# When the rows of a tile are fetched: the table FETCH on ScalarE's queue in a gated cross-attention and mixture-of-experts block

## The chip, the cores and the metric

One core of a Trainium2 chip. The metric is the device time of one execution in microseconds, lower is better. The hardware profiler records the kernel's engines: PE (TensorE, matrix products), ACT (ScalarE), DVE (VectorE), POOL (GpSimd) and SP (SyncE, which only issues transfers here), and 16 DMA engines that all queues share.

## What is computed

The input x has 4 x 256 rows of 256 channels. A gated mixing term comes first, then a gated mixture of experts with 32 experts of width 176, six of them for each row, and one shared expert of width 352:

```python
x = x + tanh(g_xattn[0]) * xattn(ctx_512, layernorm(x), W, b)
x = x + tanh(g_ffn[0]) * ffn(layernorm(x), ...)

# ffn, with T = 1024 rows, E = 32, TOPK = 6, 4 of 8 groups of experts allowed
scores = sigmoid(xf @ w_router)
combine = zeros((T, E)); combine[t, topk_idx] = topk_w
g = einsum('th,ehm->etm', xf, gate_w)
u = einsum('th,ehm->etm', xf, up_w)
eo = einsum('etm,emh->eth', silu(g) * u, down_w)
routed = einsum('te,eth->th', combine, eo)
shared = silu(xf @ sh_gate_w) * (xf @ sh_up_w) @ sh_down_w
return routed + shared
```

The kernel does not compute all 32 experts for all rows. It sorts the 6144 pairs of row and expert by expert and computes only those.

## The kernel before

**First part, to about 70 us.** SP loads the inputs and starts on the expert weights (eight groups of three transfers of 704 KB). The engines compute the mixing term, the normalised rows, the router and the choice of experts, and the shared expert. The 1024 rows lie in eight blocks of 128 (`J = 8`).

**Placing the rows.** For each of 48 combinations of block and choice, GpSimd issues one indirect DMA (`place`, line 401) that scatters 128 rows, each with its 32 weights and its index (289 numbers), into a buffer in HBM, `rows_dram`, where each expert has its own region. The semaphore `s_placed` counts three stages: the first half of the rows placed, all placed, and the unused places filled with zeros (`guard` on SP, line 313, eight transfers of 289 KB). Each tile needs one of these stages, given in the table `tiles`.

**The loop over tiles.** A tile is 128 consecutive rows of one expert's region. This input has 64 tiles, computed in four rounds of `ROUND = 16`. Each tile t goes through these steps:

- a fetch of its 128 rows from `rows_dram` into one of eight buffers (`load`, line 258). Four buffers are tiles named xg, four are pieces of the tile rows, so the trace shows either name as the destination;
- on PE, the transposing of the rows into pX (`transpose_x`, line 691), gate and up product into pG (line 697), transposing of h into pH (line 705), down product into pY (line 711). PE's order is: transpose tile t+2, gate and up of t+1, h of t, down of t-1;
- on ACT, turn t: copy of the transposed rows of t+2 (line 512), silu of t+1 (line 517), then a fetch if the table has one for this turn, then y of t-1, scaled by the weight of each row (`scale_y`, line 526);
- on DVE, turn t: copy of h (line 1028), gate (line 1024) and `take` of t+1 (lines 1034, 1037), which reads weights and indices out of the fetched rows and counts `s_taken`;
- on POOL, `add` (line 413): an indirect DMA that adds the 128 rows of y to a sum in HBM. There are two sums; even tiles go into one, odd tiles into the other. An add waits until the add before it into the same sum has landed, and until ACT has written the y.

The result y of tile t lies in one of 16 buffers by t mod 16: the first eight are slices of xnT, then scores, chosen, key and mark, and the last four are pieces of rows. POOL's program holds the 48 scatters first and the adds behind them.

```python
def load(eng, t, s, all_placed=False):
    v = eng.value_load(tiles[1:2, bass.ds(t, 1)], ...)
    at = v >> 2
    if not all_placed:
        eng.wait_ge(s_placed, (v & 3) + 1)
    if not known or t >= XRING:
        eng.wait_ge(s_xT, t - (XRING - 1))
        eng.wait_ge(s_taken, t - (XRING - 1))
    eng.dma_start(xg[s % XRING], rows_dram[bass.ds(at, P), :])
```

(Abridged.) With `XRING = 8`, the fetch of tile t reuses the buffer of tile t-8, so it waits until that tile is transposed and taken.

**Who fetches.** ACT fetches tiles 0 to 3 and SP tiles 4 to 7 before the loop. ACT fetches tiles 8 to 31 in its turns: `FETCH[t]` in line 56 is the turn in which tile t is fetched, and line 551 hands each turn its fetches. SP fetches tiles 32 to 63 in its own loop, as soon as all is placed and the buffer is free. At the end SP waits for all adds, loads the two sums (line 340), DVE adds them to xs, and SP writes the output (line 344).

```python
for i in range(2):
    for s in range(ROUND):
        turn(i, s, left=2 * ROUND, old=i, fetch=[n for n in FETCH if FETCH[n] == i * ROUND + s])
```

DMA queues in the profile: q0 carries what POOL issues, q1 what SP issues, q10 what ACT issues.

Of the kernel before, what the change touches and what calls it, by code (L numbers as in the profile page):

```python
# [19 lines left out]
ROUND = 16  # L20
XRING = 8
# [7 lines left out]
def gated_xattn_moe(nc, x, ctx, g_xattn, g_ffn, w_adj, b_adj, w_router, corr_bias, gate_w, up_w, down_w,  # L29
# [23 lines left out]
    REST = 16 * (J - JH) * TOPK  # L53
    BATCH = E // 8

    FETCH = {t: t - XRING + (t > XRING) for t in range(XRING, 2 * ROUND)}
    SEGS = 3

    SOON = E - BATCH
# [10 lines left out]
    with ExitStack() as stack:  # L70
# [168 lines left out]
        def load_last(eng):  # L239

            return eng.value_load(last_i[0:1, 0:1], min_val=LEAST - 1, max_val=ROUNDS - 2) + 1
# [197 lines left out]
        def _(act):  # L439
# [96 lines left out]
            def turn(i, s, left=ROUND, old=2, fetch=()):  # L536
                t = i * ROUND + s
                if left > 2:
                    copy_xT(t + 2, s % 2)
                if left > 1:  # L540
                    silu(t + 1, (s + 1) % 2)
                for n in fetch:
                    load(act, n, n % ROUND)
                if s:
                    scale_y(t - 1, s - 1, old > 0, i)
                elif old:
                    scale_y(t - 1, ROUND - 1, old > 1, i - 1)
# [4 lines that stand above are left out]
            last = load_last(act)  # L552
# [549 lines left out]
```

## Time and profile before

| | |
|---|---|
| device time, median of three runs | 279.45 us (277.23 to 281.16) |
| device time of the profiled execution | 277.23 us |
| its span in the profile | 275.4 us |
| busy PE, ACT, DVE, POOL | 221.5, 86.2, 123.2, 157.8 us |
| granted TensorE clock, mean | 0.89 of full |
| moved by DMA | 52.84 MB, 192 GB/s |

Busy time says which engine works most, not which one sets the end. An engine can be busy for 80% of the span and still be ahead of the work that ends last. The times in the profile count from the start of the span.

### The profile page before, as it was taken

The numbers are of one execution on the slowest core, as the hardware profiler recorded it, in microseconds if no ns is written. First come the engines' busy times: TensorE is split into PE (matmuls) and PEld (weight loads), VectorE is DVE, ScalarE is ACT, GpSimd is POOL, SyncE is SP. The second block draws the span as 40 slices with busy tenths as digits, with TensorE's granted clock in tenths as the row PEclk, the third lists the DMA queues.
The fourth block names the chain that finished last, engine by engine and source line by source line (L and its number), as shares of the span: only waits on it lengthen the run. The fifth ranks groups of instructions, "written<-read, shape, count | busy, mean of one in ns | idle before, by whom it ended". The sixth has DMA issues, their size and how long they took to land.

```text
span 275.4 us, 5125 instructions
## 1 busy us (share of the span) xinstructions
PE 221.5 (80%) x1055; PEld 173.7 (63%) x1056; DVE 123.2 (45%) x517; ACT 86.2 (31%) x237; POOL 157.8 (57%) x145
## 2 busy tenths in 40 slices
PE   7929989977059999999999999999999999920000
PEld 6918778855026777777777777777777777710000
DVE  3577988895003433444344444443444444410025
ACT  3234421110013344334444444434443444310000
POOL 6034577777777341564466765756756665756610
PEclk9775999997658999999999999999999999985555
DMA  5899999999999998999778777666766665554488
GB/s 151 249 273 258 349 316 301 298 302 313 306 374 303 304 273 235 226 199 221 170 103 165 110 114 122 108 103 114 121 103 125 103 101 58 53 61 51 51 201 287
DMA packets 41854, 52.84 MB, mean 192 GB/s; under 512 B 5576, under 2 KB 36648, under 8 KB 41832
## 3 DMA queue, kind: packets, MB, share of 16 engines
q1 hardware_dynamic: 25080, 30.59, 39.7%
q0 software_dynamic: 12128, 17.86, 35.3%
q10 hardware_dynamic: 4624, 4.15, 5.9%
q8 instruction: 8, 0.13, 0.2%
q14 instruction: 14, 0.11, 0.1%
HBM read 31.31 MB, written 21.27 MB: 191 GB/s over the span
## 4 chain that ended last, share of the span: by engine, by line
PE 66%; DMA 15%; DVE 7%; issue 3%; POOL 2%; ACTq 2%; ACT 1%; SPq 1%; POOLq 0%
PE pG L697 28%; PE pY L711 20%; PE pX L691 5%; PE pH L705 5%; PE pG L635 5%; DMA xg<-rows_dram 3%; DMA sum_dram<-rows,idx 3%; DMA badj<-in_L_xattn_b_dram 3%; DMA rows_dram<-rows,row_i 2%; PE pY L646 2%; DMA wgu<-sum_dram 2%; POOL rows_dram L401 1%; DMA sum_dram<-xnT,idx 1%; DMA sum_dram<-chosen,idx 1%; SPq L340 1%
## 5 line engine op out<-in xcount | busy, mean ns | idle before, releaser
L697 PE MATMUL pG<-wgu,sdown 128*128 x256 | 88.7, 470 | 0.5 <-ACT sdown L512 0.5
L413 POOL DMA_INDIRECT sum_dram<-xnT,idx x32 | 49.6, 1550 | 39.2 <-DMA sum_dram<-xnT,idx 14.8
L711 PE MATMUL pY<-wd,sup 88*128 x256 | 65.9, 379 | 0.0
L401 POOL DMA_INDIRECT rows_dram<-rows,row_i x48 | 47.1, 981 | 19.8 <-issue 13.8
L1028 DVE COPY sup<-pH 88x256 f32<-88x256 f32 x64 | 26.9, 420 | 64.4 <-PE pH L705 64.4
L697 PEld LDWEIGHTS pG<-wgu,sdown 128*128 128x128 f32 x256 | 45.0, 196 | 15.2 <-issue 1.9
L711 PEld LDWEIGHTS pY<-wd,sup 88*128 88x128 f32 x256 | 43.5, 190 | 3.9 <-issue 0.4
L413 POOL DMA_INDIRECT sum_dram<-rows,idx x16 | 24.8, 1547 | 14.0 <-issue 6.1
L517 ACT ACTIVATE sgate<-pG 128x176 f32<-128x176 f32 x64 | 20.3, 318 | 33.7 <-PE pG L697 33.5
L512 ACT ACTIVATE sdown<-pX 128x256 f32<-128x256 f32 x64 | 24.2, 377 | 21.0 <-PE pX L691 18.9
L705 PEld LDWEIGHTS pH<-ident,sgate 128*88 128x88 f32 x128 | 20.5, 161 | 15.5 <-DVE sgate L1024 0.3
L526 ACT ACTIVATE xnT<-pY,wt 128x256 f32<-128x256 f32 x32 | 15.2, 474 | 30.2 <-PE pY L711 12.9
L705 PE MATMUL pH<-ident,sgate 128*88 128x128 f32 x128 | 24.5, 273 | 0.0
L1024 DVE TENSOR_TENSOR sgate<-sgate,pG 128x176 f32<-128x176 f32 x64 | 20.7, 324 | 6.2 <-ACT sgate L517 6.1
L691 PE MATMUL pX<-ident,xg 128*128 128x128 f32 x64 | 13.3, 291 | 10.2 <-DMA xg<-rows_dram 10.2
L691 PEld LDWEIGHTS pX<-ident,xg 128*128 128x128 f32 x64 | 12.3, 197 | 12.9 <-issue 9.7
L1034 DVE COPY wt<-xg 128x1 f32 x32 | 4.9, 154 | 21.5 <-issue 13.2
L635 PE MATMUL pG<-xnT,sgate 128*128 128x256 f32 (+1 forms) x48 | 13.8, 413 | 0.3 <-DVE wgu L926 0.3
L1066 DVE TENSOR_TENSOR xs<-xs,wgu 128x512 f32<-128x512 f32 x4 | 2.7, 692 | 25.3 <-DMA wgu<-sum_dram 25.3
L691 PEld LDWEIGHTS pX<-ident,rows 128*128 128x128 f32 x64 | 12.5, 195 | 1.5
L646 PE MATMUL pY<-sdown,wgu 128*128 128x256 f32 (+1 forms) x48 | 12.8, 423 | 0.6 <-DVE wgu L926 0.6
L635 PE MATMUL pG<-xnT,sup 128*128 128x256 f32 (+1 forms) x48 | 13.2, 400 | 0.0
(166 smaller groups left out, 240.0 us busy)
## 6 DMA issues: line engine op xcount, KB each, us to landing
wd<-in_L_ffn_down_w_dram SPq DMA_DIRECT2D x8, 704.0 KB
wgu<-in_L_ffn_gate_w_dram SPq DMA_DIRECT2D x8, 704.0 KB
wgu<-in_L_ffn_up_w_dram SPq DMA_DIRECT2D x8, 704.0 KB
rows<-rows_dram SPq DMA_DIRECT2D x20, 144.5 KB, 2.5
xg<-rows_dram ACTq DMA_DIRECT2D x16, 144.5 KB, 5.8
rows_dram<-zeros SPq DMA_DIRECT2D x8, 289.0 KB, 4.7
xg<-rows_dram SPq DMA_DIRECT2D x16, 144.5 KB, 2.6
sum_dram<-zeros POOLq DMA_DIRECT2D x2, 1152.0 KB, 13.1
```

Source lines behind the costliest of these rows:

```text
L401: pool.indirect_dma_start(rows_dram[:, :], bass.IndirectOffsetOnAxis(ap=row_i[:, j, k:k + 1], axis=0), rows[:, j, :], None).then_inc(done, 16)
L413: pool.indirect_dma_start(sums_dram[INTO[s]][:, :], bass.IndirectOffsetOnAxis(ap=idx[:, s:s + 1], axis=0), y[s], None, compute_op=ALU.add) ...
L512: nc.scalar.activation(xT[:, par, :, :].rearrange("p k t -> p (k t)"), pX[par][:, 0:K * P], ACT.Copy).then_inc(s_xTc, 1)
L517: nc.scalar.activation(sg[:, par, :], pG[par][:, 0:M], ACT.Silu).then_inc(s_silu, 1)
L635: ins = nc.tensor.matmul(pG[u % 2][0:m, i * GROUP * P:(i + 1) * GROUP * P], w[:, k, c], xnT[:, k, b * GROUP * P:(b + 1) * GROUP * P], star ...
L646: ins = nc.tensor.matmul(pY[j % 2][:, 0:H], sh[0:m, b % 2, i, (j % GROUP) * P:(j % GROUP + 1) * P], sdown[0:m, i, :], start=(i == 0), stop ...
L691: ins = nc.tensor.transpose(pX[par][:, k * P:(k + 1) * P], xg[s][:, 0:H].rearrange("t (p k) -> t k p", k=K)[:, k, :], ident[:, :])
L697: ins = nc.tensor.matmul(pG[par][:, 0:2 * M].rearrange("t (g m) -> t g m", g=2), xT[:, par, k, :], wgu[:, bass.ds(e, 1), :, k, :].rearrang ...
L705: ins = nc.tensor.transpose(pH[par][0:MI, i * P:(i + 1) * P], h[:, par, :].rearrange("t (p i) -> t i p", i=I)[:, i, :], ident[:, :])
L711: ins = nc.tensor.matmul(pY[par][:, 0:H], hT[0:MI, par, i, :], wd[:, bass.ds(e, 1), i, :], start=(i == 0), stop=(i == I - 1))
L1024: V.tensor_tensor(h[:, par, :], sg[:, par, :], pG[par][:, M:2 * M], ALU.mult).then_inc(s_h, 1)
L1028: V.tensor_copy(hT[0:MI, par, :, :].rearrange("p i t -> p (i t)"), pH[par][0:MI, 0:I * P]).then_inc(s_hTc, 1)
```

## The change

Only the table FETCH is different. A fetch stays the same piece of ACT's program, but stands in another turn.

```diff
-    FETCH = {t: t - XRING + (t > XRING) for t in range(XRING, 2 * ROUND)}
+
+    CLOSE, WIDE = 4, 6
+    FETCH = {XRING: 0} | {t: t - CLOSE for t in range(XRING + 1, ROUND + 1)}
+    FETCH |= {t: max(t - WIDE, ROUND - CLOSE + (t - ROUND) // 2) for t in range(ROUND + 1, 2 * ROUND)}
```

| tile | turn before | turn now |
|---|---|---|
| 8 | 0 | 0 |
| 9, 10, ... 16 | 2, 3, ... 9 | 5, 6, ... 12 |
| 17 | 10 | 12 |
| 18, 19 | 11, 12 | 13, 13 |
| 20, 21, ... 31 | 13, 14, ... 24 | 14, 15, ... 25 |

Three lines are added above the rest of the function, so a line of before stands three lines lower in the changed kernel.

The first place is ACT's program at turns 2 and 3, which begin with the copy of pX into sdown. `TENSOR_LOAD tiles` to `DMA` is one fetch. This is the kernel before, with tile 9's fetch and tile 10's:

```order
L512 ACTIVATE sdown<-pX 128x256 [waits s_xT]
L517 ACTIVATE sgate<-pG 128x176 [waits s_gu]
L245 TENSOR_LOAD tiles
L245 ISA x2
L249 REGISTER_ALU x2
L258 ISA [waits s_placed,s_taken,s_xT]
L258 DMA xg<-rows_dram 128x289
L526 ACTIVATE xnT<-pY,wt 128x256 [waits s_taken,s_y]
L512 ACTIVATE sdown<-pX 128x256 [waits s_xT]
L517 ACTIVATE sgate<-pG 128x176 [waits s_gu]
L245 TENSOR_LOAD tiles
L245 ISA x2
```

The same engine from the same turn 2 on in the changed kernel, up to the fetch of tile 9 in turn 5:

```order
L515 ACTIVATE sdown<-pX 128x256 [waits s_xT]
L520 ACTIVATE sgate<-pG 128x176 [waits s_gu]
L529 ACTIVATE xnT<-pY,wt 128x256 [waits s_taken,s_y]
L515 ACTIVATE sdown<-pX 128x256 [waits s_xT]
L520 ACTIVATE sgate<-pG 128x176 [waits s_gu]
L529 ACTIVATE xnT<-pY,wt 128x256 [waits s_taken,s_y]
L515 ACTIVATE sdown<-pX 128x256 [waits s_xT]
L520 ACTIVATE sgate<-pG 128x176 [waits s_gu]
L529 ACTIVATE xnT<-pY,wt 128x256 [waits s_taken,s_y]
L515 ACTIVATE sdown<-pX 128x256 [waits s_xT]
L520 ACTIVATE sgate<-pG 128x176 [waits s_gu]
L248 TENSOR_LOAD tiles
```

Turns 2, 3 and 4 are without a fetch, and the first one, of tile 9, stands behind the silu of turn 5.

The second place is ACT's turn 12 in the changed kernel, from its silu to its y, which goes into mark:

```order
L520 ACTIVATE sgate<-pG 128x176 [waits s_gu]
L248 TENSOR_LOAD tiles
L248 ISA x2
L252 REGISTER_ALU x2
L261 ISA [waits s_placed,s_taken,s_xT]
L261 DMA xg<-rows_dram 128x289
L248 TENSOR_LOAD tiles
L248 ISA x2
L252 REGISTER_ALU x2
L261 ISA [waits s_placed,s_taken,s_xT]
L261 DMA xg<-rows_dram 128x289
L529 ACTIVATE mark<-pY,wt 128x256 [waits s_taken,s_y]
```

Two fetches, tiles 16 and 17, stand in one turn ahead of one y, where every turn before had at most one.

## Rows read from the trace of the kernel before

**Rows 1.** The page's part 4: the chain's shares of the span, by engine

```profile
PE 66%; DMA 15%; DVE 7%; issue 3%; POOL 2%; ACTq 2%; ACT 1%; SPq 1%; POOLq 0%
```

**Rows 2.** The chain in order of time, 225 to 276 us: start, length, what

```profile
241.88 0.48 ACT rows L526
...
242.51 3.87 DMA sum_dram<-xnT,idx
```

**Rows 3.** Timeline of POOL (start, length, operation, idle before), 50 to 276 us

```profile
98.89 1.61 POOL L413 DMA_INDIRECT sum_dram<-xnT,idx  x1 [6.40 <-DMA rows_dram<-rows,row_i]
...
109.14 1.55 POOL L413 DMA_INDIRECT sum_dram<-xnT,idx  x1 [6.75 <-DMA sum_dram<-xnT,idx]
...
147.45 1.55 POOL L413 DMA_INDIRECT sum_dram<-xnT,idx  x1 [0.73 <-ACT xnT L526]
...
254.31 1.55 POOL L413 DMA_INDIRECT sum_dram<-rows,idx  x1 [0.94 <-issue]
...
261.03 1.55 POOL L413 DMA_INDIRECT sum_dram<-rows,idx  x1 [0.58 <-issue]
```

**Rows 4.** Timeline of ACT, 80 to 244 us, asked in two stretches

```profile
90.74 0.34 ACTq L258 DMA_DIRECT2D xg<-rows_dram  x1
...
98.20 0.34 ACTq L258 DMA_DIRECT2D rows<-rows_dram  x1
...
129.42 0.47 ACT L526 ACTIVATE xnT<-pY,wt 128x256 f32<-128x256 f32 x1 [1.28 <-PE pX L691]
...
238.40 0.47 ACT L526 ACTIVATE rows<-pY,wt 128x256 f32<-128x256 f32 x1 [0.77 <-PE pY L711]
```

**Rows 5.** Timeline of PE, 66 to 130 us

```profile
80.52 2.71 PE L697 MATMUL pG<-wgu,sdown 128*128 x4 [0.48 <-ACT sdown L512]
...
95.60 0.39 PE L691 MATMUL pX<-ident,rows 128*128 128x128 f32 x2
...
98.32 1.35 PE L697 MATMUL pG<-wgu,sdown 128*128 x4
...
100.59 0.39 PE L691 MATMUL pX<-ident,xg 128*128 128x128 f32 x2
...
125.77 0.39 PE L691 MATMUL pX<-ident,xg 128*128 128x128 f32 x2
```

**Rows 6.** DMA queues and issues (size, median us to landing), 60 to 65 us

```profile
rows_dram<-rows,row_i POOLq DMA_INDIRECT x5, 6.1
```

**Rows 7.** DMA queues and issues (size, median us to landing), 88 to 99 us

```profile
q10 hardware_dynamic: 473, 0.49, 15.8%
...
xg<-rows_dram ACTq DMA_DIRECT2D x3, 144.5 KB, 6.9
...
rows_dram<-rows,row_i POOLq DMA_INDIRECT x4, 6.8
```

**Rows 8.** DMA queues and issues (size, median us to landing), 99 to 110 us

```profile
q0 software_dynamic: 288, 0.26, 15.0%
...
xg<-rows_dram ACTq DMA_DIRECT2D x1, 144.5 KB, 4.9
sum_dram<-xnT,idx POOLq DMA_INDIRECT x3, 9.2
```

**Rows 9.** DMA queues and issues (size, median us to landing), 110 to 120 us

```profile
xg<-rows_dram ACTq DMA_DIRECT2D x3, 144.5 KB, 3.4
...
sum_dram<-xnT,idx POOLq DMA_INDIRECT x4, 4.7
```

**Rows 10.** DMA queues and issues (size, median us to landing), 120 to 130 us

```profile
rows<-rows_dram ACTq DMA_DIRECT2D x3, 144.5 KB, 4.6
```

**Rows 11.** Busy time by stretch, granted TensorE clock (PEclk), DMA share

```profile
61.80:65.20 3.40, 2.00 (x9) 1.69 (x10) 2.94 (x11) 0.00 (x0) 2.48 (x4) 0.89 1.03 338
65.20:68.60 3.40, 3.26 (x9) 2.24 (x7) 0.58 (x2) 0.00 (x0) 2.49 (x3) 0.61 0.84 290
100.60:125.80 25.20, 25.20 (x122) 19.55 (x121) 10.00 (x40) 10.44 (x30) 10.87 (x7) 1.00 0.98 222
```

## The prediction

> **What bounds the kernel now.** I read the page first and then the engine whose last instruction ends the work, because the two disagree. The page's chain gives TensorE 66% of the span [rows 1], and a reader who stops there expects every stall of TensorE to lengthen the run one for one. The chain in order of time shows why that is wrong. It leaves TensorE through ACT's y of the tile at 241.88 us and goes on to the add of 242.51 us [rows 2]. The add of 242.51 is an add from xnT, and y[0] to y[7] are the slices of xnT. Of the 16 y buffers the first eight are in xnT, four in other tiles, and the last four in rows. So the add of 242.51 is that of tile 55, the last from xnT, while ACT at 241.88 is writing the y of tile 62, one of the last four. The two events only happen to stand 0.15 us apart (241.88 + 0.48 to 242.51). The add of tile 55 waited for another add, not for TensorE.
>
> GpSimd's own timeline confirms it. The add of tile 0 is issued at 98.89, that of tile 16 at 147.45, that of tile 60 at 254.31 and the last, tile 63, at 261.03 [rows 3]. ACT wrote the y of tile 16 at 129.42 and that of tile 60 at 238.40 [rows 4]. From tile 0 on the adds run behind; they are two chains (even and odd tiles, one for each sum), where each add waits until the one before it in its chain has landed. The last loads of the sums and the output come behind the add of 261.03. **The bound from 98.89 on is the chain of adds.** TensorE, busy without a gap at full clock (25.20 us of 25.20 in the stretch 100.60 to 125.80, granted clock 1.00 [rows 11]), is the second bound, and its distance is the room that decides this case. It is smallest near the end: tile 60's y is ready at 238.40 + 0.47, an add could follow 0.15 later, and it is issued at 254.31. **Room: 254.31 - 239.02 = 15.3 us.** At tile 16 it is 147.45 - 130.04 = 17.4.
>
> The pace of the adds has two parts. Tiles 0 to 16 take 147.45 - 98.89 = 48.56 us, 3.04 a tile; tiles 16 to 63 take 261.03 - 147.45 = 113.58 us for 47, 2.42 a tile [rows 3]. The first part is slow because DMAs are slow there: an add lands after 9.2 us in 99 to 110 us and after 4.7 in 110 to 120 [rows 8, 9], against 3.87 at 242.51 [rows 2]. The DMA engines are busy 98% of that stretch [rows 11].
>
> **The change, part by part.** Nothing is added or removed: ACT issues the same 24 fetches (tiles 8 to 31), each of the same five groups of instructions, later in its program. Tile 8 stays. Tiles 9 to 16 move from turn t-7 to turn t-4, tiles 17 and 18 to five turns ahead, tiles 19 to 31 to six. SP's fetches from tile 32 on wait for the tile eight before them, as now.
>
> *First effect, TensorE has to wait for rows.* The fetch in turn 5 is issued at 98.20 [rows 4], 2.6 us behind the transposing of tile 7 at 95.60 [rows 5]. In turn 5 now stands tile 9, which TensorE wants at 100.59 [rows 5]. It was issued at 90.74 [rows 4], a lead of 9.9 us that becomes 2.4. Landing took 6.9 us there [rows 7], so TensorE waits. In general the fetch of tile n leaves 2.6 us behind the transposing of n-2. With T for the start of a transposing and L for the landing, T(n) is the later of T(n-1) + 2.5 and T(n-2) + 2.6 + L. A period of TensorE is 2.495 us (95.60 to 100.59 is two of them), so any L over 2.4 us costs. With L = 6.9, 6.0, 4.9, 3.4 and then 4.6 while the zeros are written (6.0 is a value that I put between 6.9 and 4.9; the others are [rows 7 to 10]): T(9) = 98.20 + 6.9 = 105.1; T(10) = 107.6; T(11) = 105.1 + 2.6 + 4.9 = 112.6; T(12) = 115.1; T(13) = 112.6 + 7.2 = 119.8; T(14) = 122.3; T(15) = 127.0; T(16) = 129.5. Tile 17 is issued in the same turn as 16, 1 us later (the length of one fetch on ACT): 122.3 + 2.6 + 1.0 + 4.6 gives 130.5, so T(17) = 132.0, and from here the lead is enough again: T(19) = 137.0. It was 125.77 [rows 5]. **TensorE's lag at full clock: 11.2 us.** The two doubled turns, 12 and 13, put 1 us more on ACT each, of which half may reach TensorE; I take this as inside the bound below.
>
> The clock can add to that. The stretch 61.80 to 65.20 had TensorE busy 2.00 of 3.40 us and the following one was granted 0.61, a mixture of the two levels, 2.4 and 1.2 GHz [rows 11]. At 1.2 GHz a pair of tiles' first product took 2.71 us for four matmuls, at 2.4 GHz 1.35 [rows 5], so a tile costs about 5.0 instead of 2.5. In the stalled stretch of the recursion TensorE is busy 2.5 of 3.6 us, 69%, somewhat more than the 59% which was followed by a fall. The first wait, 100.6 + 2.5 down to 105.1, is near certain to bring one. If one tile in ten stood at the low level the lag would be 13.7; I take **13.5 us**, since landing hides part of a slow tile. Lower bound 7: L at 3.4 throughout, which gives (2.6 + 3.4 - 5.0) x 4 pairs = 4, and the first wait of 4.5 less what overlaps. Upper bound: the first wait and ten tiles at the low level, 4.5 + 10 x 2.5 = 29.5.
>
> The Trainium skill, TensorE: Matmul & The Clock Gate, section HAM oscillation, says that waits for DMA between short pieces of work let the clock fall again and again, so that the pieces themselves run cold. By that rule the upper bound is the outcome; what it would do to the time here is the second rival below.
>
> *Second effect, the chain of adds meets fewer other DMAs.* ACT's queue had 15.8% of the engines in 88 to 99 us [rows 7], all of it the fetches that now leave that stretch. What it did to the row scatters is visible: they landed after 6.1 us at 60 to 65 [rows 6], before ACT fetched, and after 6.8 here [rows 7]. The last scatter releases the first add, so 0.7 us. The first pair of adds took 9.2 to land [rows 8]; with ACT's fetches half as dense, an eighth of the engines less in its way, I take 9% of it, 0.8. The remaining seven pairs until 147.45 wait 4.7 each and see fetches every 3.6 us instead of every 2.5; 3% of 4.7, 0.14, makes 1.0. **Sum 2.5 us.** Bounds: nothing at all, and the whole excess over the undisturbed pace, 48.56 - 16 x 2.42 = 9.9, plus 0.7.
>
> The Trainium skill, DMA: Bandwidth & Descriptors, section Queues, rings and completion order, says that each DMA engine goes round the queues that have work, a packet at a time. By that rule the adds' queue would move from one turn in three to one in two while ACT's is empty and the first landing would fall from 9.2 to about 6; by it the sum would be some 5 us. The scatters, which fell by a tenth only, speak against so much.
>
> *The two together.* The adds end earlier by the second effect as long as TensorE's lag stays below the room. The change of the time is the larger of -2.5 and (lag - 15.3): with 13.5 that is -1.8. The lag has just about used the room up, so the gain is cut from 2.5 to 1.8. The profiled execution took 277.23 us (span 275.4 and 1.8 around it); it is also the lowest of the three, the median being 279.45. I take the difference from the median: 279.45 - 1.8 = **277.6 us**. Runs lie from 277.23 to 281.16, 0.6 to 0.8% from the median, and 2% is 5.6 us.
>
> **Rivals.**
>
> *TensorE is the bound after all.* If the page's chain were right as it stands, the lag of 11 to 13.5 us would go straight into the time: 291 to 293 us. Against it stands the add of tile 60 at 254.31, 15 us behind its y. I give it no chance apart from the next one.
>
> *The clock falls and the lag outruns the room (slower).* The mechanism is the same wait for rows, in turns 5 to 12, and each tile that follows it at 1.2 GHz. It decides from a lag of 15.3 us on: from there every microsecond of lag is one of time, and 2% slower needs 20.9, the first wait and seven tiles at the low level over the landing waits. At the upper bound of 29.5 it gives +14.2, 293.7 us; three to five slow tiles more than I assumed give +3 to +8, 282 to 287. For it: 69% busy is near the 59% that was followed by a fall. Against it: a tile at the low level keeps TensorE busy without a gap, and landing then hides.
>
> *The adds run free (faster).* If ACT's fetches are what slows the early adds, the sum is 5 to 10 us and the time 270 to 275, provided that the lag stays under 15.3 less the gain, 5 to 10 us, which the recursion at full clock already exceeds. It needs landings near 3.5 us from tile 10 on; fewer fetches in flight could bring them.
>
> *Nothing changes* within noise, the fetches being a fifth of the traffic beside weights and zeros: 279.5. This lies in the same range as the forecast.
>
> **How the numbers follow.** The forecast with its neighbours (-3.5 to +2): 0.66, with the case without an effect in it. Lag beyond the room by 2 to 5.6 us: 0.06. Beyond that: 0.15. Adds free: 0.13, nearly all of it over 2% faster. So faster 0.13, same 0.72, slower 0.15. The range leaves out one in ten on each side: down into the free adds to 272.5, up into the slow clock to 285.
>
> **What would show it.** In the changed profile: TensorE idle before the transposing line (L694 there) with the fetch as releaser in some eight places between 100 and 135 us, 8 to 14 us in sum; tile 9 transposed near 105; tiles 17 on without such waits; the last TensorE matmul at 253 to 256 instead of 241.9; the first add near 98.2, the last near 259; adds of the last tiles released by ACT's y about as often as by an earlier add, the distance of tile 60 shrunk to a microsecond or so. If the distance is still over 8 us, the lag was overrated and the second effect alone sets the time. If the granted clock shows low stretches through 105 to 140 us and every add waits for its y up to the end, the slower rival holds. The forecast is wrong if landings grow as the fetches stand closer to the adds, for then both terms turn against it.

## The result, and the profile after

| | before | changed |
|---|---|---|
| device time, median | 279.19 us (277.23 to 281.16, 4 runs) | 288.73 us (287.89 to 289.43, 4 runs) |
| profiled execution, its span | 277.23, 275.4 us | 288.16, 286.3 us |
| ratio | | 1.034, 95% interval 1.026 to 1.042 |

The change makes the kernel slower by 3.4% in this comparison, some 9.5 us. The forecast was 277.6 us with a range to 285. The loss is not a fixed one: in a later comparison, on chip 8, the same kernel was only 0.9% slower. Medians here are of all runs, ratios of those near the fastest of each kernel, so the two can differ.

GpSimd's timeline after (start, length, operation, idle before) answers to [rows 3]: the adds of tiles 0, 2, 16, 60 and 63.

```profile
101.64 1.61 POOL L416 DMA_INDIRECT sum_dram<-xnT,idx  x1 [6.53 <-ACT xnT L529]
...
111.15 1.55 POOL L416 DMA_INDIRECT sum_dram<-xnT,idx  x1 [6.01 <-DMA sum_dram<-xnT,idx]
...
155.90 1.55 POOL L416 DMA_INDIRECT sum_dram<-xnT,idx  x1 [1.01 <-DMA sum_dram<-rows,idx]
...
265.61 1.55 POOL L416 DMA_INDIRECT sum_dram<-rows,idx  x1 [1.19 <-issue]
...
272.15 1.55 POOL L416 DMA_INDIRECT sum_dram<-rows,idx  x1 [0.49 <-issue]
```

ACT's timeline after answers to [rows 4]: the fetches of tiles 9, 11, 12 and 13, the y of tile 16 and, late, that of tile 60.

```profile
108.24 0.34 ACTq L261 DMA_DIRECT2D xg<-rows_dram  x1
...
119.64 0.34 ACTq L261 DMA_DIRECT2D xg<-rows_dram  x1
...
123.18 0.34 ACTq L261 DMA_DIRECT2D rows<-rows_dram  x1
...
127.68 0.34 ACTq L261 DMA_DIRECT2D rows<-rows_dram  x1
...
154.36 0.47 ACT L529 ACTIVATE xnT<-pY,wt 128x256 f32<-128x256 f32 x1 [1.16 <-PE pX L694]
...
263.78 0.47 ACT L529 ACTIVATE rows<-pY,wt 128x256 f32<-128x256 f32 x1 [0.77 <-PE pY L714]
```

Read the two together. The y of tile 16 ends at 154.83 and its add goes out at 155.90. The y of tile 60 ends at 264.25 and its add goes out at 265.61. The distance that was 17.4 and 15.3 us before (with 0.15 for the step between) is about 1 us. From tile 8 on the adds follow TensorE, and TensorE sets the end. The room of the prediction is used up entirely. The y of tile 60 is 25.4 us later than before (263.78 against 238.40), 25.4 less the room of 15.3 is 10.1, and with the 1.2 us by which the add still trails its y it is the 11.3 us between the adds of tile 60 (265.61 against 254.31).

TensorE's timeline shows where the 25.4 us come from. First the kernel before, the transposing of tile 8 (that of tile 19 is the last of [rows 5]):

```profile
98.09 0.39 PE L691 MATMUL pX<-ident,xg 128*128 128x128 f32 x2
```

Then the changed kernel. The rows are the transposing of tiles 4, 8 and 9, the products behind tile 9, then those around tile 11, and the transposing of tile 19.

```profile
95.23 0.70 PE L694 MATMUL pX<-ident,rows 128*128 128x128 f32 x2 [5.46 <-DMA rows<-rows_dram]
...
108.13 0.39 PE L694 MATMUL pX<-ident,xg 128*128 128x128 f32 x2
...
114.64 0.70 PE L694 MATMUL pX<-ident,xg 128*128 128x128 f32 x2 [3.86 <-DMA xg<-rows_dram]
115.60 2.71 PE L700 MATMUL pG<-wgu,sdown 128*128 x4 [0.25 <-issue]
...
123.07 0.44 PE L694 MATMUL pX<-ident,xg 128*128 128x128 f32 x2
124.41 1.45 PE L700 MATMUL pG<-wgu,sdown 128*128 x4 [0.90 <-ACT sdown L515]
...
151.27 0.39 PE L694 MATMUL pX<-ident,xg 128*128 128x128 f32 x2
```

**There are two parts.** From tile 8 to tile 19 TensorE takes 43.1 us (151.27 - 108.13) where it took 27.7 before: 15.5 us, the work of the change. But tile 8 itself is 10.0 us later than before (108.13 against 98.1), ahead of the first turn that the change touches. It begins with tile 4, which TensorE waits for until 95.23.

The windows view of the changed kernel (length, then busy time of PE, PEld, DVE, ACT and POOL, granted clock, DMA share, GB/s) splits the first part. It answers to the last line of [rows 11].

```profile
108.00:115.00 7.00, 3.14 (x16) 2.17 (x14) 1.46 (x7) 1.54 (x4) 3.10 (x2) 0.94 0.80 201
115.00:121.00 6.00, 5.75 (x15) 3.78 (x14) 1.00 (x4) 1.22 (x4) 2.48 (x2) 0.51 0.69 138
121.00:133.00 12.00, 8.58 (x36) 5.52 (x34) 3.01 (x12) 3.27 (x10) 5.25 (x4) 1.00 1.01 229
133.00:138.00 5.00, 4.51 (x13) 3.23 (x14) 1.00 (x4) 1.31 (x4) 1.55 (x1) 0.66 0.61 112
108.10:151.30 43.20, 34.46 (x134) 23.92 (x134) 11.16 (x45) 11.74 (x33) 18.75 (x13) 0.88 0.75 158
```

In 43.2 us TensorE is busy for 34.5 and idle for 8.7. The same eleven periods took 27.7 busy us before. So 8.7 us are waits, and the same work takes 6.8 us longer. Most of that is the clock: 0.51 granted right behind the first wait, 0.66 around tile 14. The mean of 0.88 over 43.2 us stands for some 5.2 us at most (0.12 x 43.2). The rest lies in stretches at full clock: 121 to 133 has 36 matmuls in 8.58 us, which take 7.4 at the pace of before (134 in 27.7 us). The pieces there stand behind short waits; why they are longer is not shown.

The second part is seen on SP. First SP's timeline of the changed kernel, then that of the kernel before: a weight transfer of group 5, and the fetches of tiles 4 to 7 behind it.

```profile
61.76 9.31 SPq L283 DMA_DIRECT2D wd<-in_L_ffn_down_w_dram  x1
...
80.08 6.96 SPq L261 DMA_DIRECT2D rows<-rows_dram  x4
```

```profile
56.23 7.27 SPq L280 DMA_DIRECT2D wd<-in_L_ffn_down_w_dram  x1
...
71.02 9.05 SPq L258 DMA_DIRECT2D rows<-rows_dram  x4
```

SP issues in order, and one issue of weights holds it for 9.31 us here, while the one just before it took 0.58. I read that as a full queue; no row shows how full the queue is. In this execution everything on SP is 5.5 us late at 61.76 and 9 us late at 80.08, so tile 4 is late. No instruction on SP, ACT or PE up to there differs between the kernels. Tile 4 was in time by little in the kernel before as well. TensorE's timeline of before_again, a second profile of it, has a short wait for that tile:

```profile
88.08 0.50 PE L691 MATMUL pX<-ident,rows 128*128 128x128 f32 x2 [0.81 <-DMA rows<-rows_dram]
```

### The profile page after: what moved, and what is told of

Same layout as the page of the kernel before. It is cut to its first block, busy times and chain, and to the rows that moved or that the text cites. A ratio compares the mean times of both kernels' runs of the same rounds, so it can differ in the third digit from the quotient of the medians.

```text
span 286.3 us, 5125 instructions
## 1 busy us (share of the span) xinstructions
PE 234.0 (82%) x1055; PEld 179.9 (63%) x1056; DVE 123.4 (43%) x517; ACT 86.7 (30%) x237; POOL 157.6 (55%) x145
## 4 chain that ended last, share of the span: by engine, by line
PE 51%; SPq 28%; DMA 14%; issue 3%; ACT 1%; ACTq 1%; DVE 0%; POOLq 0%
PE pG L700 25%; PE pY L714 17%; SPq L289 16%; SPq L283 8%; DMA rows<-rows_dram 7%; PE pX L694 5%; PE pH L708 4%; DMA xg<-rows_dram 3%; DMA sum_dram<-rows,idx 3%; DMA wgu<-sum_dram 2%; SPq L278 1%; SPq L343 1%; SPq L271 1%; DVE xs L1075 0%; ACT sgate L520 0%
## 5 line engine op out<-in xcount | busy, mean ns | idle before, releaser
L700 PE MATMUL pG<-wgu,sdown 128*128 x256 | 92.5, 486 | 3.6 <-ACT sdown L515 2.1
L416 POOL DMA_INDIRECT sum_dram<-xnT,idx x32 | 49.6, 1550 | 43.3 <-DMA sum_dram<-xnT,idx 24.7
L714 PE MATMUL pY<-wd,sup 88*128 x256 | 68.2, 390 | 0.0
L700 PEld LDWEIGHTS pG<-wgu,sdown 128*128 128x128 f32 x256 | 46.4, 202 | 20.3 <-issue 7.7
L714 PEld LDWEIGHTS pY<-wd,sup 88*128 88x128 f32 x256 | 45.1, 197 | 4.1 <-issue 0.2
L520 ACT ACTIVATE sgate<-pG 128x176 f32<-128x176 f32 x64 | 20.3, 317 | 44.3 <-PE pG L700 44.3
L708 PEld LDWEIGHTS pH<-ident,sgate 128*88 128x88 f32 x128 | 20.7, 162 | 16.8 <-issue 2.2
L708 PE MATMUL pH<-ident,sgate 128*88 128x128 f32 x128 | 25.3, 280 | 0.0
L694 PE MATMUL pX<-ident,xg 128*128 128x128 f32 x64 | 14.0, 304 | 13.0 <-DMA xg<-rows_dram 13.0
L529 ACT ACTIVATE xnT<-pY,wt 128x256 f32<-128x256 f32 x32 | 15.1, 473 | 30.3 <-PE pY L714 17.8
L694 PE MATMUL pX<-ident,rows 128*128 128x128 f32 x64 | 13.2, 289 | 7.4 <-DMA rows<-rows_dram 7.4
L694 PEld LDWEIGHTS pX<-ident,rows 128*128 128x128 f32 x64 | 12.4, 198 | 10.3 <-DMA rows<-rows_dram 8.6
L638 PE MATMUL pG<-xnT,sgate 128*128 128x256 f32 (+1 forms) x48 | 14.7, 434 | 0.0
## 6 DMA issues: line engine op xcount, KB each, us to landing
sum_dram<-zeros POOLq DMA_DIRECT2D x2, 1152.0 KB, 14.2
```

Of the source, the lines that this page charges most:

```text
L416: pool.indirect_dma_start(sums_dram[INTO[s]][:, :], bass.IndirectOffsetOnAxis(ap=idx[:, s:s + 1], axis=0), y[s], None, compute_op=ALU.add) ...
L638: ins = nc.tensor.matmul(pG[u % 2][0:m, i * GROUP * P:(i + 1) * GROUP * P], w[:, k, c], xnT[:, k, b * GROUP * P:(b + 1) * GROUP * P], star ...
L694: ins = nc.tensor.transpose(pX[par][:, k * P:(k + 1) * P], xg[s][:, 0:H].rearrange("t (p k) -> t k p", k=K)[:, k, :], ident[:, :])
L700: ins = nc.tensor.matmul(pG[par][:, 0:2 * M].rearrange("t (g m) -> t g m", g=2), xT[:, par, k, :], wgu[:, bass.ds(e, 1), :, k, :].rearrang ...
L708: ins = nc.tensor.transpose(pH[par][0:MI, i * P:(i + 1) * P], h[:, par, :].rearrange("t (p i) -> t i p", i=I)[:, i, :], ident[:, :])
L714: ins = nc.tensor.matmul(pY[par][:, 0:H], hT[0:MI, par, i, :], wd[:, bass.ds(e, 1), i, :], start=(i == 0), stop=(i == I - 1))
```

## The experiments

Times are medians, each with that of the kernel before on the same chip. T8, T19 are starts of transposing, Y60 and A60 the y and the add of tile 60 in the profiled execution, us. The experiments are named as in the expectations; "none" stands where the record has no ratio. Theory A, in the expectations, is that TensorE can already be late at tile 8, and that this uses up part of the room. Theory A' adds where it comes from, SP's late fetch of tiles 4 to 7, and that the room hides it in the kernel before.

| kernel | this | before | ratio (interval) | T8 | T19-T8 | Y60 | A60 | span |
|---|---|---|---|---|---|---|---|---|
| before, first profile | | 279.19 | | 98.1 | 27.7 | 238.4 | 254.3 | 275.4 |
| changed, first profile | 288.73 | 279.19 | 1.034 (1.026 to 1.042) | 108.1 | 43.1 | 263.8 | 265.6 | 286.3 |
| before_again | 278.61 | 280.0 | 0.995 (0.989 to 1.002) | 98.9 | 27.4 | 239.3 | 255.0 | 276.3 |
| close_only | 283.83 | 280.0 | 1.000 (0.990 to 1.010) | 99.2 | 44.3 | 256.0 | 257.8 | 279.0 |
| wide_only | 281.73 | 280.0 | none | 99.9 | 31.4 | 243.8 | 257.4 | 279.0 |
| pe_lag20 | 306.33 | 280.0 | 1.095 (1.085 to 1.104) | 97.1 | 66.3 | 275.9 | 277.7 | 298.3 |
| after_again | 286.45 | 281.88 | one run | 105.8 | 44.1 | 262.4 | 264.2 | 284.6 |
| ahead5_after | 278.25 | 281.88 | 0.992 (0.984 to 1.000) | 96.8 | 43.3 | 252.6 | 257.3 | 278.0 |
| sums4_before | 280.46 | 281.88 | 0.992 (0.981 to 1.003) | 111.2 | 27.6 | 251.8 | 253.6 | 277.6 |
| sums4_after | 292.82 | 281.88 | 1.043 (1.034 to 1.051) | 106.0 | 44.4 | 262.9 | 264.7 | 288.8 |
| after_third | 280.73 | 278.65 | 1.009 (1.001 to 1.018) | 106.0 | 42.2 | 260.7 | 262.6 | 284.0 |
| pe_lag16 | 286.3 | 278.65 | none | 103.3 | 44.3 | 260.2 | 262.0 | 283.7 |
| ahead5_before | 277.63 | 278.65 | 0.998 (0.989 to 1.007) | 95.0 | 38.7 | 246.4 | 260.0 | 280.4 |
| sums4_ahead5 | 282.13 | 278.65 | 1.016 (1.009 to 1.022) | 99.1 | 43.7 | 255.3 | 257.1 | 281.2 |
| act8_before | 277.13 | 278.15 | 0.992 (0.976 to 1.009) | 99.4 | 27.5 | 239.6 | 250.6 | 271.0 |
| act8_after | 277.25 | 278.15 | 0.999 (0.985 to 1.012) | 96.1 | 45.1 | 253.8 | 255.6 | 276.4 |
| act8_sums3 | 272.72 | 278.15 | 0.978 (0.965 to 0.991) | 97.8 | 38.4 | 249.3 | 251.2 | 273.0 |
| act8_lag10 | 279.41 | 278.15 | 1.011 (1.001 to 1.022) | 98.5 | 37.8 | 248.8 | 258.9 | 280.1 |

Single executions of the kernel before lie between 274.48 and 285.82 us over these chips, so a profile and the median of the same kernel can differ by several microseconds; a stretch of one timeline is compared with the same stretch of another, and the medians with medians.

**before_again.** No edit.

> The kernel before once more, unchanged, for a second profile. Theory A (the room was measured in the fastest execution): the add of tile 60 now follows its y by clearly less than 15.3 us, because tiles 4 to 8 are transposed some us later, as in the profile of the changed kernel (tile 8 at 108.1 against 98.1). Rival B (the changed kernel itself causes the later start): tile 8 is transposed near 98 again and the distance is 14 to 16 us. Time 277 to 281 us by both.

Tile 8 was transposed at 98.9 and the distance at tile 60 was 15.1 us (255.0 - 239.3 - 0.62). So the distance of 15.3 was not a chance value of the fastest execution, and this run went as its rival B said, not as theory A. An execution with a late tile 4 was caught only with other kernels.

**close_only** and **wide_only**, the two halves of the change.

```diff
+    FETCH |= {t: t - 4 for t in range(XRING + 1, ROUND + 1)}                                  # close_only
+    FETCH |= {t: max(t - 6, 12 + (t - ROUND) // 2) for t in range(ROUND + 1, 2 * ROUND)}      # wide_only
```

> Only the first half of the change: tiles 9 to 16 fetched in turn t-4, tiles 17 to 31 as before. Theory A: this half makes TensorE wait, so it carries nearly all of the loss: +6 to +10 us, TensorE losing 13 to 16 us between the transposing of tile 8 and of tile 19. Rival C (the loss comes from turns 12 and 13 with two fetches and from the shorter lead of tiles 17 on): +0 to +3 us.

> Only the second half of the change: tiles 17 to 31 as in the changed kernel, tiles 9 to 16 as before (turn t-7). Theory A: a lead of five to six turns covers landings of 3.4 to 4.6 us, so 0 (within 0.5%). Rival C: +5 us or more.

The first half alone has the whole stall: 44.3 us from tile 8 to 19. TensorE's and GpSimd's timelines of close_only show tile 9 (transposed at 106.67 after a wait) and the adds of tiles 60 and 61, the first 1.4 us behind the end of a y that starts at 256.00.

```profile
106.67 0.70 PE L692 MATMUL pX<-ident,xg 128*128 128x128 f32 x2 [4.87 <-DMA xg<-rows_dram]
```

```profile
257.83 1.55 POOL L414 DMA_INDIRECT sum_dram<-rows,idx  x1 [1.53 <-issue]
259.68 1.55 POOL L414 DMA_INDIRECT sum_dram<-rows,idx  x1 [0.30 <-issue]
```

The room was gone here too, but with tile 8 on time at 99.2 the span was only 279.0. The medians, 283.83 against 280.0 us, are 1.4% apart. The ratio is 1.000, but it rests on the three lowest of ten executions, which lie between 278.49 and 286.52. So this half can cost a few microseconds or nearly nothing, and the +6 to +10 us that I expected of it were not there (+3.8 in the median). The second half costs TensorE 4 us (31.4 against 27.4), more than the 0 expected, and the distance at tile 60 was still 13.0, so it was hidden; its four times, 276.39 to 285.64, say no more.

**pe_lag20** and **pe_lag16**: extra matmuls of 128 columns on TensorE behind the product of tile 8, with all transfers left as before (174 and 72 of them).

```diff
                         gate_up(t + 1, (s + 1) % 2, e_next)
+                    if first and s == 7:
+                        for _ in range(174):
+                            nc.tensor.matmul(pX[0][:, 256:384], ident[:, :], ident[:, :], start=True, stop=True)
```

> The kernel before with 174 extra matmuls of 128 columns on TensorE behind the gate and up product of tile 8 in turn 7, into an unused half of a PSUM bank; some 20 us of lag without any change of the transfers and without idle time, output unchanged. If the room is 15.3 us in a typical execution: +4 to +5 us. Theory A (typical room 5 to 8 us): +12 to +15 us. Rival: TensorE sets the end with no room: +20 us.

> The kernel before with 72 extra matmuls behind tile 8's product: by the 174 of the run before (38.7 us from tile 8 to 16 in excess of 20.1) this is 16 us of lag, as large as the one of the changed kernel, with the fetches where they were and TensorE never idle. Theory A': the same loss as in the changed kernel, +4 to +10 us. Rival (the change costs by its transfers, or by the clock behind the waits): less than half of that.

The 174 matmuls took 39 us, not 20: each float32 product stands in the trace as two MATMULs of 0.11 us, and I had counted one. The larger lag is the better measurement. ACT's and GpSimd's timelines of pe_lag20, the y of tile 60 and its add:

```profile
275.88 0.47 ACT L526 ACTIVATE rows<-pY,wt 128x256 f32<-128x256 f32 x1 [0.77 <-PE pY L711]
```

```profile
277.71 1.55 POOL L413 DMA_INDIRECT sum_dram<-rows,idx  x1 [1.53 <-issue]
```

38.9 us of lag between tiles 8 and 19 (66.3 - 27.4) lengthen the span by 22.0 against before_again (298.3 - 276.3). So 16.9 us were hidden, near the 15.3 of the profile (tile 8 was 1.8 us earlier here). The medians give somewhat less: 306.33 against 280.0, so 12.6 of the 38.9 were hidden. That settles that TensorE does not set the end before and that the room is real. pe_lag16 has the size of the change's lag, 16.9 us, with 0.3 us of waiting and a granted clock of 1.00 from tile 8 to 19. It took 286.3 against 278.65 us in the median (280.65 to 291.07). A lag alone, without waits for rows, is thus enough for a loss of several microseconds, but the size does not match the changed kernel's: after_third, on the same chip, lost 2.1 us. pe_lag16's fetch of tiles 4 to 7 shows the second part in a kernel that does not have the change. SP's timeline:

```profile
76.91 6.10 SPq L258 DMA_DIRECT2D rows<-rows_dram  x4
```

Those fetches go out 5.9 us later than in the first profile before (71.02), and tile 8 is transposed 5.2 us later.

**after_again** and **after_third**, the changed kernel on chips 1 and 8.

> The changed kernel once more, for a second profile. Both theories: 288 to 289 us, y of the last tiles directly ahead of their adds. Theory A: the transposing of tile 8 may lie anywhere from 98 to 108 us; its distance to that of tile 19 is 41 to 44 us, against 27.7 before.

> The changed kernel, timed on one chip together with the three below. Theory A' (a lag of some 16 us from the fetches in turns 5 to 12, plus 0 to 10 us from SP's late fetch of tiles 4 to 7, less a room of 15.3 us): +5 to +10 us against before, its spread from run to run following the start of tile 4.

All three profiles of the changed kernel agree in the first part, 42.2 to 44.1 us from tile 8 to 19, and in a late tile 8, 105.8 to 108.1. But after_third was 1.009 of before, +2.1 us in the median where theory A' had +5 to +10, and its three executions that were not profiled took 279.53 to 281.81 us, the profiled one 285.82. That the start of tile 4 differed between them is an inference. In the seven profiles in which the adds follow their y with two sums, the span is Y60 + 22.2 to 23.5; by that an execution of 279.6 us would have tile 8 at about 100, as close_only had.

Where the late start comes from stays open. Every profile of a kernel with the whole new table and SP's fetches as they were has tile 8 at 105.8 to 108.1 (sums4_after too), so the table itself is not excluded. Against it: nothing ahead of tile 8 differs in the program, and pe_lag16 and sums4_before, without the change, have it at 103.3 and 111.2. The four profiles of chip 12 have it at 97.1 to 99.9, those of chips 1 and 8 with these fetches at 103.3 to 111.2, so the chip may have a part in it.

**ahead5_after** and **ahead5_before**: one group of weights fewer ahead of the fetches of tiles 4 to 7.

```diff
-    AHEAD = 6
+    AHEAD = 5
```

> The changed kernel with one group of expert weights fewer ahead of SP's fetches of tiles 4 to 7 (AHEAD = 5 for 6), so that those fetches cannot stand behind a full queue. Theory A (lag gathered before tile 8 uses the room up): tile 4 is no longer waited for, the end comes 5 to 9 us earlier than in the changed kernel, +1 to +4 us to before. Rival (only the landings in turns 5 to 12 matter): no difference to the changed kernel, +9 us.

> The kernel before with AHEAD = 5, so that SP's fetches of tiles 4 to 7 stand ahead of the weights of group 5. Theory A': the late start of tile 4 is hidden by the room before, so only the slow executions gain: 0 to -4 us in the median, lowest time unchanged, narrower spread. Rival (the early stretch costs one for one before as well): -5 us or more.

The changed kernel goes from 286.45 (one run) to 278.25 us on that chip, 8.2 less; before took 281.88 there, and the interval touches 1.000, so it is not shown to be faster than before. I had expected it 1 to 4 us slower. Tile 8 came at 96.8. TensorE's lag of 15.9 us between tiles 8 and 19 was all there, and it no longer cost anything measurable. The kernel before gained nothing in the median, 277.63 against 278.65: a late tile 4 is hidden there, as theory A' said. It also got a new wait, for SP's signal that the weights of tile 9 are there. TensorE's timeline of ahead5_before:

```profile
109.05 2.71 PE L697 MATMUL pG<-wgu,sdown 128*128 x4 [8.65 <-SPq L264]
```

That is 8.65 us of waiting, and still the two fastest of the four executions took 276.36 and 276.37 us, against 276.16 for the fastest of before. This profile is of the slowest, 282.19.

**sums4_before**, **sums4_after** and **sums4_ahead5**: four sums in place of two.

```diff
-SUMS = 2
+SUMS = 4
-    INTO = [0, 1] * (ROUND // SUMS)
+    INTO = list(range(SUMS)) * (ROUND // SUMS)
```

> The kernel before with four sums in place of two, so that an add waits for the one four tiles earlier. If the chain of adds sets the end before, it runs at the pace of GpSimd's issue (1.85 us a tile) and catches up with TensorE: the last add moves from 261 to some 246 us, and two more sums to clear, load and add cost 4 to 7 us behind it: -6 to -11 us. If TensorE set the end, +4 to +7 us.

> The changed kernel with four sums. With the adds out of the way the waits of TensorE show in full. Theory A: 12 to 16 us slower than four sums on the kernel before, so +3 to +8 us to before. Rival (the change costs only through the adds): equal to four sums on the kernel before.

> The kernel before with both four sums and AHEAD = 5. With neither the chain of adds nor the late tile 4 in the way TensorE alone sets the end: y of tile 63 near 243, the last add near 246, 18.5 us behind it as in four sums on the kernel before: some 266 us, -12 to -15 us. Rival (four sums slow the loop or the start by their traffic): no better than AHEAD = 5 alone.

With four chains the adds follow their y from tile 1 on in sums4_before and from tile 8 on in all three kernels (within 1.4 us at tiles 8, 16 and 60), so it is the landing of the add before that spaces them in the kernel before. But the two gains that I expected, 6 to 11 and 12 to 15 us, did not come: the ratios are 0.992 and 1.016. Clearing two more sums takes DMA time early, and SP is later still. SP's and TensorE's timelines of sums4_before:

```profile
84.75 7.40 SPq L258 DMA_DIRECT2D rows<-rows_dram  x4
```

```profile
97.83 0.70 PE L691 MATMUL pX<-ident,rows 128*128 128x128 f32 x2 [10.67 <-DMA rows<-rows_dram]
```

Tile 8 came at 111.2, and the 15 us won at the adds were lost there and in the longer end (the last add stands 18.5 us before the end of the span, 14.4 before). In sums4_ahead5 TensorE waited 11.7 us for the signal that the weights are there instead. sums4_after against sums4_before is the cost of the change with no room at all: 292.82 against 280.46, 12.4 us. In the profiles it is 16.8 between tiles 8 and 19, less 5.2 by which tile 8 was later in sums4_before: 11.6, near the 11.2 between the spans. Against before it is +10.9, more than the +3 to +8 expected.

**act8_before**, **act8_after**, **act8_lag10** and **act8_sums3**: ACT, idle there while it waits for tile 0, fetches tiles 4 to 7 itself, so they do not stand behind the weights.

```diff
-            for t in range(XRING // 2, XRING):
-                load(sp, t, t)
...
-            for t in range(XRING // 2):
+            for t in range(XRING):
                 load(act, t, t)
```

(act8_lag10 has 45 extra matmuls besides, act8_sums3 three sums, `INTO = [s % SUMS for s in range(ROUND)]`.)

> The kernel before with tiles 4 to 7 fetched by ACT, directly behind its fetches of tiles 0 to 3, instead of by SP behind the weights. Theory A' (a late tile 4 is hidden by the room before): the same time as before within 1%, tile 8 transposed at 96 to 99 us in the profile, an add of tile 60 14 to 17 us behind its y. Rival (SP's late fetch costs before as well): -3 us or more.

> The changed kernel with the same edit. Theory A': tile 8 at 96 to 99, tile 19 some 43 us later, y of tile 60 near 254 to 256, and the end from the rule end of span = y of tile 60 + 22.6: 277 to 279 us of span, so 0 to +3 us to before, and no execution above +5. Rival (the 10 us between the chips come from somewhere else): +5 to +9 us in part of the runs.

> Tiles 4 to 7 fetched by ACT, the table FETCH of before, and 45 extra matmuls behind tile 8's product, 10 us of lag for TensorE. With a room of 14 to 15 us that is hidden: 0 (within 1%). Rival (typical room 5 us or less even with tile 4 in time): +5 us.

> Tiles 4 to 7 fetched by ACT, the table FETCH of before, and three sums in place of two. If the chain of adds sets the end of the kernel before: adds follow their y directly at the end, y of tile 60 near 239, last add 247 to 250, one sum more to load and add (some 2 us): 265 to 270 us, -9 to -13 us. Rival (the adds are bound by something else than the landing of the add before): -3 us at most.

With this edit the changed kernel is at 0.999 of before, and in the median equal to act8_before (277.25 and 277.13 us), although TensorE still loses 17.7 us between tiles 8 and 19. So with tile 4 in time no loss is measured. It is weaker proof than ahead5_after, as on this chip, 8, the unedited changed kernel had lost only 2.1 us. And the room is not fixed by tile 8 alone. ACT's and GpSimd's timelines of act8_before, the y and the add of tile 60:

```profile
239.60 0.47 ACT L524 ACTIVATE rows<-pY,wt 128x256 f32<-128x256 f32 x1 [0.77 <-PE pY L709]
```

```profile
250.56 1.55 POOL L411 DMA_INDIRECT sum_dram<-rows,idx  x1 [1.62 <-issue]
```

That is a room of 10.3 us, not the 14 to 17 expected, with tile 8 at 99.4: here the adds themselves were earlier, by 3.8 us against the first profile (250.56 against 254.31). Set beside act8_after, TensorE is 14.2 us later at tile 60 (17.7 less the 3.3 by which tile 8 was earlier) and the add 5.0, so this pair of profiled executions differs by some 5 us (spans 276.4 and 271.0) with tile 4 in time in both.

act8_lag10 had 10.3 us of lag (37.8 - 27.5), and its add of tile 60 still stood 9.4 us behind its y. ACT's and GpSimd's timelines of act8_lag10:

```profile
248.83 0.47 ACT L524 ACTIVATE rows<-pY,wt 128x256 f32<-128x256 f32 x1 [0.77 <-PE pY L709]
```

```profile
258.89 1.55 POOL L411 DMA_INDIRECT sum_dram<-rows,idx  x1 [1.67 <-issue]
```

So TensorE did not set the end there. But the ratio is 1.011 with an interval just above 1.000 (from 1.001), and 279.41 is 2.3 us above act8_before: the chain of adds ended at 265.31 in that profile, against 261.03. It was the same in wide_only and ahead5_before, the other two profiles with a lag inside the room: their last adds went out at 264.07 and 266.47, against 257.08, 261.03 and 261.52 in the three without a lag. So a lag inside the room may not be quite free; three profiles on each side do not settle it, and no run says why.

act8_sums3 is the fastest kernel here: 272.72 us, 2.2% below before (interval 0.9 to 3.5%), though only 5.4 us and not the 9 to 13 expected. It is also below act8_before (277.13). GpSimd's timeline of its last five adds, tiles 59 to 63:

```profile
248.08 1.55 POOL L411 DMA_INDIRECT sum_dram<-mark,idx  x1 [0.95 <-ACT mark L524]
251.15 1.55 POOL L411 DMA_INDIRECT sum_dram<-rows,idx  x1 [1.53 <-issue]
253.00 1.55 POOL L411 DMA_INDIRECT sum_dram<-rows,idx  x1 [0.30 <-issue]
254.85 1.55 POOL L411 DMA_INDIRECT sum_dram<-rows,idx  x1 [0.30 <-DMA sum_dram<-rows,idx]
256.70 1.55 POOL L411 DMA_INDIRECT sum_dram<-rows,idx  x1 [0.30 <-issue]
```

The last four leave 1.85 us apart, at the pace of issue, and that of tile 60 goes out 1.4 us behind its y (249.32 + 0.47), so the landing of an add no longer sets the end. TensorE waited 7.5 us for the weights of tile 9, the next thing to take away; that was not tried.

## Why the prediction was wrong

- **The bound, the chain of adds, and the room at tile 60: right for the execution that was profiled**, and for before_again (15.1). pe_lag20 hides 16.9 us by its profile, in act8_lag10 the add still stands 9.4 us behind its y, and four sums let the adds follow their y.
- **The step that failed is the term "lag - 15.3".** It takes the room of one execution as given and counts TensorE's lag only from tile 8 on; a later tile 8 stood in it at nothing. In the changed profile tile 8 came 10.0 us later (108.1 against 98.1), because tile 4 did, and used the same room. So 5.3 us were left: my lag of 13.5 gives +8.2, and with the 1.2 us by which the add still trails its y +9.4, near the measured 9.5. Without that lateness the measured lag of 15.5 would have given +0.2, inside the range. In the kernel before, a late tile 8 costs nothing, which is why nothing on its chain pointed to it: SP's fetch of tiles 4 to 7 had 7.27 us of issue of one weight transfer ahead of it, and tile 4 was in time by little. It was not that the room had been read in the fastest of the executions: before_again, near the median with 278.12 us, has the same room. Why tile 8 was late in every profile of the unedited changed kernel is open. That its lateness carries the loss is shown best by ahead5_after, 8.2 us against a single run.
- **TensorE's lag from the waits: right in kind, 15.5 us against 13.5.** It was made up otherwise. At full clock I had 11.2 us of waiting; it was 8.7. The clock was to add 2.3; slower work added 6.8, of which the granted clock accounts for at most 5.2. The skill's rule that I cited for the clock, that waits for DMA between short pieces of work let them run cold (Trainium skill, TensorE: Matmul & The Clock Gate, section HAM oscillation), agrees with the three low stretches behind waits (0.50 granted at 94 to 100 us, then the 0.51 and 0.66), though not with the bound of ten slow tiles. The "2.6 us behind the transposing of tile n-2" was also too short. The fetch of tile 13 left at 127.68, 4.6 us behind the transposing of tile 11 at 123.07, because the copy and product of tile 11 in between had lost their own lead (0.90 us of waiting for ACT at 124.41). The landing of tile 9 was shorter in exchange, about 6.4 against 6.9; that of tile 13 was not (4.7 against 4.6).
- **The faster adds: failed, 2.5 us expected, none seen.** The add of tile 0 went out at 101.64, 99.0 and 98.8 us in the three profiles of the changed kernel against 98.89 and 99.3 before. From the add of tile 0 to that of tile 4, ahead of those that wait for TensorE, they took 16.6, 17.1 and 17.2 us against 15.8 and 16.0: 0.6 to 1.4 us slower. The first ones did land sooner (8.6, 9.0 and 8.6 us in the median of 99 to 110 us, against 9.2 and 9.1), but from tile 2 to tile 4 the adds took 7.1 to 7.3 us against 5.6 and 5.9. The step from a scatter landing of 6.1 against 6.8 us to a gain was read from too few landings. The estimate by the skill's rule of queues in turn (Trainium skill, DMA: Bandwidth & Descriptors, section Queues, rings and completion order), some 5 us, was further off.
- **The rival that held** is the slower one, a lag beyond the room from turns 5 to 12. It had 0.21, too little. Its sum was also too low: three to five slow tiles more than the one assumed in the 13.5 give +5.7 to +10.7, 285 to 290 us, and not +3 to +8, 282 to 287. What decided was less the clock, which I had named, than the lag already there at tile 8, which I had not.

## What to carry to other kernels

A slack read between two engines is that of one execution: ask what else can vary ahead of the point where it is read, and read it in a second profile. Here one kernel's slack held in two profiles (15.3 and 15.1) and was still gone in the changed kernel's. Work that is hidden in the same slack, here a fetch of rows behind the issue of weights, costs nothing until a second delay joins it, so the costs are to be added before the room is subtracted. And a lead shorter than one landing can cost more than the waits themselves: here 8.7 us of waits came with 6.8 us of slower work.

## What the runs showed of the hardware

The issue of one 704 KB weight transfer held SP for 0.58 us in one place and 9.31 us in the next (changed kernel, at 61.06 and 61.76), and earlier in the same trace for 13.15 us (at 23.11). In the stretch from 0.5 to 40 us, where the kernels do not differ, 269 and 260 GB/s were moved in the two profiles of the kernel before and 246, 248 and 254 in the three of the changed kernel, and the fetches of tiles 4 to 7 went out at 71.0 and 71.7 against 80.1, 78.2 and 78.6 us. TensorE was at 1.2 GHz for about a quarter of the stretch from tile 8 to 19 (mean granted clock 0.88 over 43.2 us): behind a wait of 3.86 us, and again around tile 14, behind waits of 0.45, 0.47, 1.50 and 0.59 us. In pe_lag16, busy for 43.99 of 44.3 us, it kept the full clock. With two sums an add waits for the landing of the one two tiles before it, 2.42 us a tile late in the kernel before; with three, the last four adds left 1.85 us apart.
